# The order of TensorE's products in a fused mixer and router: gate product behind the third convolution chunk, rank products behind the first

**Profile.** How to read it: one execution, slowest core, us unless ns; L and a number is a source line. 1 busy time by engine, 2 the same in 40 slices (tenths; PEclk the granted TensorE clock), 3 DMA queues, 4 the chain that set the end, 5 groups by cost and what they waited for, 6 DMA issues and landing times. The chain is left out here.

```text
span 723.8 us, 18221 instructions
## 1 busy us (share of the span) xinstructions
PE 599.2 (83%) x5034; PEld 519.2 (72%) x5034; DVE 549.8 (76%) x2152; ACT 478.3 (66%) x1229; POOL 431.7 (60%) x456
## 2 busy tenths in 40 slices
PE   6659999999999999998989975159999999999300
PEld 3557887778777778876877754149999999989300
DVE  3536898898889877987877875439988888988365
ACT  3557786768777766876867752248888888878300
POOL 2212326766675764667477657707777777767674
PEclk9878999999999989999999975569999999999755
DMA  5142334444433443453345340447777776766199
GB/s 204 54 147 88 119 90 148 141 127 118 148 121 106 141 151 105 115 152 119 97 130 157 117 122 31 112 127 193 204 198 195 199 199 192 202 183 186 44 377 319
DMA packets 89654, 108.19 MB, mean 149 GB/s; under 512 B 11330, under 2 KB 66244, under 8 KB 87540
## 3 DMA queue, kind: packets, MB, share of 16 engines
q1 hardware_dynamic: 70708, 81.68, 39.7%
q0 software_dynamic: 8768, 18.24, 7.3%
q10 hardware_dynamic: 10112, 7.49, 3.2%
HBM read 77.27 MB, written 23.80 MB: 140 GB/s over the span
## 5 line engine op out<-in xcount | busy, mean ns | idle before, releaser
L1634 POOL DMA_INDIRECT pair_out<-yb,target x144 | 146.5, 1017 | 62.6 <-issue 43.6
L718 POOL DMA_INDIRECT lists<-ext,pos x128 | 131.7, 1029 | 34.7 <-issue 33.9
L791 ACT ACTIVATE seg<-csb,cs 128x128 f32<-128x128 f32 x256 | 81.7, 391 | 81.4 <-DMA csb<-cs_rows 58.8
L90 PE MATMUL bank<-hs_hi,w_up_hi 128*128 128x256 f32 x288 | 88.7, 308 | 0.8
L92 PE MATMUL bank<-hs_hi,w_up_lo 128*128 128x256 f32 x288 | 82.3, 286 | 0.0
L91 PE MATMUL bank<-hs_lo,w_up_hi 128*128 128x256 f32 x288 | 82.1, 285 | 0.0
L1709 PE MATMUL bank<-wo_sb,act_t 128*128 128x128 f32 x576 | 77.5, 278 | 2.5 <-DVE act_t L1753 2.5
L90 PE MATMUL bank<-tap_x_hi,h_hi 128*128 128x256 f32 x256 | 76.9, 301 | 0.0
L681 POOL TENSOR_TENSOR xd<-xc,dec_in 128x256 f32<-128x256 f32 x48 | 29.2, 623 | 78.1 <-issue 39.8
L91 PE MATMUL bank<-tap_x_lo,h_hi 128*128 128x256 f32 x256 | 75.7, 296 | 0.0
L92 PE MATMUL bank<-tap_x_hi,h_lo 128*128 128x256 f32 x256 | 75.6, 295 | 0.0
(11 more groups left out here) (259 smaller groups left out, 1754.9 us busy)
## 6 DMA issues: line engine op xcount, KB each, us to landing
w1b<-w SPq DMA_DIRECT2D x72, 258.0 KB
csb<-cs_rows SPq DMA_DIRECT2D x16, 1024.0 KB, 4.8
xb<-lists SPq DMA_DIRECT2D x72, 132.0 KB
pair<-pair_out SPq DMA_DIRECT2D x16, 512.0 KB, 10.0
ecs<-ecs_rows SPq DMA_DIRECT2D x32, 192.0 KB, 3.4
xa<-u SPq DMA_DIRECT2D x16, 256.0 KB, 4.5
xr<-u SPq DMA_DIRECT2D x16, 256.0 KB, 3.0
c_both<-bc_t SPq DMA_DIRECT2D x32, 128.0 KB
```

Source lines behind the costliest of these rows:

```text
L90: pe.matmul(out, left_hi, right_hi, start=start, stop=False)
L718: pool.indirect_dma_start(out=g.lists, out_offset=bass.IndirectOffsetOnAxis(ap=pos[q][:, k, c:c + 1], axis=0), in_=ext[:, c, :], in_offset ...
L791: last = act.activation(seg[c % 2][:, h, :], csb[q][:, m, :], ACT.Relu, bias=cs[q][:, m:m + 1])
L1634: pool.indirect_dma_start(out=g.pair_out, out_offset=bass.IndirectOffsetOnAxis(ap=target[q][:, s:s + 1], axis=0), in_=yb[q][:, s, :], in_o ...
```

**Old kernel.**

| what | value |
|---|---|
| median of 3 runs | 718.64 us (717.6 to 720.83) |
| the profiled execution's own time; its span | 725.54 us; 723.8 us |
| busy, share of the span: TensorE, VectorE, ScalarE, GpSimd | 83%, 76%, 66%, 60% |
| granted TensorE clock, 58 to 420 us (mixer) | 0.98 |
| TensorE busy, 58 to 420 us | 343.54 of 362 us |
| ScalarE's waits for the reload `csb`, 100 to 416 us | 47.2 us in 13 stops, longest 5.1 us |
| VectorE's waits for ScalarE's `bc_sloped`, same stretch | 15.3 us in 12 stops |

**Computes.**

```python
xt = xBC.transpose(0, 2, 1)
conv = jax.lax.conv_general_dilated(xt, conv_w, (1,), [(KSIZE - 1, 0)], dimension_numbers=('NCH', 'OIH', 'NCH'))
conv = conv + conv_b[None, :, None]
conv = jnp.maximum(conv, 0) + prelu_a * jnp.minimum(conv, 0)
...
Y, _ = _ssd(x, A_t, Bmat, Cmat, L // 4)
...
gate_logits = jnp.einsum('btd,ed->bte', x, Wg)
gate_scores = jax.nn.softmax(gate_logits, axis=-1)
topk_val, topk_idx = jax.lax.top_k(gate_scores, TOP_K)
...
x = x + ga * _L0_attn_ref(h, ...)
h = _layernorm(x, axis=-1) * (1 + cb) + sb
x = x + gb * _L0_ffn_ref(h, ...)
```

**Patch.** Two products of TensorE's queue change places with a chunk of the convolution. The rank products, which stood ahead of the first chunk, now stand behind it. The gate product, which stood ahead of the third chunk, now stands behind it. No instruction is added or taken away, and the other engines' queues are as they were.

```diff
                 if has(b, 0):
                     c_b(b, r, q)
+                if has(b, 1):
+                    conv_x(*f, 0)
                 if has(b, -2):
                     rank(*s)
                 if has(b, 1):
-                    conv_x(*f, 0)
                     sums(*f)
...
                 if has(b, 0):
                     turn_back(b, r, q)
+                if has(b, 1):
+                    conv_x(*f, 2)
                 if has(b, -1):
                     gate(*t)
                 if has(b, 1):
-                    conv_x(*f, 2)
                     conv_x(*f, 3)
                     b_by_token(*f)
```

**Forecast.** It took TensorE as busy almost throughout the mixer, with the delay looping through VectorE, ScalarE and the reload. 718.6 - 6 gained + 11 lost gave near 724 us; it predicted 723.5 us, between 712 and 731.

**Effect.** The kernel now needs 2.8% more time.

The kernel with the change took 739.38 us (median of 4 runs, 738.55 to 742.29) against 719.11 us before on the same chip: a ratio of 1.0276, interval 1.0234 to 1.0317. That is 20 us slower, outside the range of 712 to 731 us.

The account below looks back on a forecast made before the run.

Parts of the forecast that it names:

- the gain set against it: 16-batch mixer, TensorE: its 7.9 us of waits at the gate product go, about 6 us kept over all.
- The step that VectorE stands still at `list_rows` for about 0.8 us, 0.9 us with the rest, in about 12 steps, 11 us in all: Mixer, VectorE: ranks end about 1.7 us later, so it and its queue stand still; 11 us lost.
- The step that TensorE's wait of 7.9 us at the gate product goes, and about 6 us of it are kept: Mixer, TensorE: behind the third chunk the gate product finds ScalarE's copy ready; 7.9 us go, about 6 us kept.
- a gain ahead of that stop only lengthens it: TensorE at VectorE's selection: in the 9 steps that stop there, time gained earlier only makes that wait longer.
- 4 of 13 steps would escape it: TensorE's wait for the selection: perhaps 4 of 13 steps keep 1 to 2 us each, about 6 us over all.
- The step that the delay passes through ScalarE and the reload of the running sums into the next selection: Later second weights delay ScalarE's subtraction and copy; the reload comes some 0.6 us later, with it VectorE's next selection.
- The rival of 711 us: Mixer: the reload has slack in most steps, gate stops worth their whole 7.9 us; 711 us; any faster result given 0.20.

**Why the prediction was wrong.**

The direction and the mechanism of the loss were right. The size of the loss was not, nor was the gain set against it: 739.4 us against 723.5 predicted.

**The main cause.** The rank products behind the first convolution chunk make VectorE, which works its queue in order, stop at `list_rows` in each of 13 mixer steps: 23.8 us in all, where it had no stop before, and those 13 steps grew by 22.9 us (320.5 to 343.4). The selection, which the ranks need, comes ahead of x's second half on VectorE, and the chunk needs that half. So the ranks, which TensorE could do at once and hide in its wait for the half, now come a whole chunk later. With `list_rows` put behind the 1.1 us residual on VectorE, and nothing else changed, the stop fell to 4.7 us and the ratio from 1.028 to 1.008. With the rank products moved alone, the stop was 14.2 us and the ratio 1.020.

**The step that VectorE stands still at `list_rows` for about 0.8 us, 0.9 us with the rest, in about 12 steps, 11 us in all: mis-sized.** The stop is 1.83 us on average (23.8 us in 13 steps). Two things were missed. The 0.8 us were read from a step of the kernel before in which TensorE was the late one (the selection was made at 273.14, the ranks began at 276.03); where VectorE's selection is the late one, as in all 13 steps of the kernel after, the stop is 1.1 us at the full clock. And in 8 of 13 steps the chunk ahead of the ranks ran partly or wholly at the lower of TensorE's two clocks: the granted clock over it was 0.50 to 0.70, it took 2.4 to 3.1 us instead of 1.7, and the stop was 1.8 to 2.6 us. With the C·B product done four times to keep TensorE at work ahead of the chunk, the granted clock was 1.00, no stop was over 1.14 us, and their sum was 13.3 us. The prediction had no term for the clock.

**The step that TensorE's wait of 7.9 us at the gate product goes, and about 6 us of it are kept: half wrong, and then turned round.** The wait did go. But with the gate product moved alone the kernel took 718.8 us, a ratio of 0.996 with an interval that just includes 1, and TensorE's wait for the selection rose from 5.8 to 12.6 us: 6.8 us came back. The 13 steps got 2.8 us shorter, not 6. That a gain ahead of that stop only lengthens it was said; that 4 of 13 steps would escape it was wrong: with the gate product moved alone, the ranks start within 0.3 us of the selection in all 13. Beside the moved ranks the gate's move costs: the 13 steps take 343.4 us with both moves and 334.9 us with the ranks alone, though the intervals of the two whole-kernel ratios overlap (1.0234 to 1.0317, 1.0109 to 1.0292). Without the wait at the gate, TensorE's idle time is gathered in front of the first chunk (23.8 us there, 15.0 us with the ranks alone), and the clock over the mixer is 0.95 instead of 0.98.

**The step that the delay passes through ScalarE and the reload of the running sums into the next selection: borne out.** ScalarE's waits for VectorE's weights rose from 21.3 to 49.4 us while its wait for the reload stayed at 52 to 53 us, so the reload moved later as a whole: the subtraction that waits for it starts 16.4 us after the step's selection on average, 14.8 before. In the kernels with a stop the steps' growth is close to the stop's sum (22.9 for 23.8, 14.4 for 14.2, 4.9 for 4.7 us), but 8.2 for 13.3 us where the clock was held at full; that gap was not explained.

**The rival of 711 us, that the reload has slack and the gate's stops are worth all they show:** no kernel's median came near it. Even the gate's move alone, which leaves VectorE unhindered, was within half a per cent of the kernel before (718.8 us).

**What stays open.** With `list_rows` behind the residual and the C·B product done four times, a ratio of 1.004 (1.0009 to 1.0072) is left. It isn't in the 13 steps of the profile (318.3 us, 320.5 before). From the first C·B product to the first selection, ahead of these steps, the two kernels with repeated products take 51.6 and 52.6 us, and the five others 48.1 to 50.5; that points to the repeated products and does not prove it.

**What to carry to other kernels.**

Before a product is moved back in one engine's queue, look at who takes its result and what stands behind that reader in its own in-order queue: a product of 0.4 us, put behind a chunk of 1.7 us, made its reader stop for 14.2 us in 13 steps, and for 23.8 us with the gate product moved too. The steps grew by about as much, because the reader stood ahead of the chain that closes the loop from step to step. A wait in front of a small product may be free, as here where the ranks were done in time that TensorE had to wait for x's second half anyway. And a wait taken out ahead of another wait of the same engine can come back at the second, as 6.8 of 7.9 us did here: price it by the run of that move alone, not by the wait's sum.

**What the hardware showed that was not expected.**

In the kernel with both moves TensorE's clock fell behind waits of at most 2.6 us, in a stretch where the engine was busy for 330.35 of 362 us. In the 8 steps with long stops, TensorE had waited 0.9 to 2.6 us just ahead of the first convolution chunk; the one with 0.9 us had a wait of 1.2 us for a transfer shortly before. But the chunks at 125.6 and 313.8 us ran at the full clock behind waits of 1.99 and 2.18 us, so the length of the wait alone doesn't tell. At the lower clock a chunk's products follow each other every 0.21 us (288.50, 288.71, 288.92), at the full clock every 0.12 us (314.21, 314.33, 314.44). The Trainium skill, "TensorE: Matmul & The Clock Gate", section "What's actually happening", tells of two states, 1.2 and 2.4 GHz, set by how busy the engine has been. This trace agrees: the spacing in the chunk at 287.2 us goes from 0.12 to 0.21 us within two products, a factor of about 1.8, and the granted clock was 1.00 over five of the 13 chunks and down to 0.50 over the others. With the ranks moved alone, TensorE's idle time was split between the gate product (6.5 us) and the chunk (15.0 us), and the clock was 0.98; with some 1.3 us of repeated products a step it was 1.00.
